# Two of 64 row gathers of the second edge loop moved from GpSimd to the DMA queues of ScalarE and SyncE

## What was changed

In rounds 0 to 47 GpSimd gathers 62 tiles; the last two tiles of the last group (`G[:, 15, 2]` and `G[:, 15, 3]`) are brought in row by row, 128 rows of one tile by SyncE's queue and 128 rows of the other by ScalarE's. Each of the two engines loads the tile's indices as one row, reads eight or ten of them at a time into registers and issues one DMA of 512 bytes per row. TensorE takes these two tiles first in the round's last pair and signals `rows_used` after them. ScalarE's copy of a pair's sums moves one step later in its program, behind the rows of the next step. SyncE loads types and places of both halves of a round at its start, ahead of its rows. The semaphores of the second load of x are those of the first.

```diff
+ACT_ROWS = (20, 20, 20, 20, 16, 16, 16, 0)
+SP_ROWS = (32, 32, 32, 32, 0, 0, 0, 0)
...
+def row_gather(eng, to, table, rows, at, n, size, top, landed):
+
+    for a in range(at, at + n, size):
+        regs = [eng.alloc_register(f"row{next(NUMBERS)}") for _ in range(size)]
+        eng.load(regs, rows[0:1, a:a + size])
+        for m, r in enumerate(regs):
+            v = eng.snap(r, min_val=0, max_val=top)
+            eng.dma_start(to[a + m:a + m + 1, :], table[bass.ds(v, 1), :]).then_inc(landed, 16)
+        for r in regs:
+            eng.free_register(r)
...
# SyncE
                         def step(i, q):
                             p = PPL * i + q
+                            last = isinstance(i, int) and i == L1I - 1
                             if q % QUAD == QUAD - 1 and not (isinstance(p, int) and p + PPL >= NPAIR):
                                 for n in range(q - QUAD + 1, q + 1):
-                                    sp.wait_ge(l1_gathered[n], 16 * 2 * GT * (i + 1))
-                                sp.nop(nofuse=True)
+                                    sp.wait_ge(l1_gathered[n], landed_in(i, n))
+                                    sp.nop(nofuse=True)
                                 indices(p + PPL - QUAD + 1, q - QUAD + 1)
-                            if q % OCT == 0:
-                                c, n = q // OCT, 2 * i + q // OCT
-                                if there(n - 2):
-                                    sp.wait_ge(hot_ready, OCT * (n - 2) + OCT)
+                            if q == 0:
+                                for c in range(2):
+                                    kinds(2 * i + c, c)
+                                if there(i - 1) and not last:
+                                    sp.wait_ge(rows_used, i)
                                     sp.nop(nofuse=True)
-                                sp.dma_start(typ[:, c, :], type_cols[:, bass.ds(n * TPI, TPI)]).then_inc(kinds_loaded[c], 16)
-                                sp.dma_start(relc[:, c, :], relc_tab[:, bass.ds(n * TPI, TPI)]).then_inc(kinds_loaded[c], 16)
+                            if SP_ROWS[q] and not last:
+                                if q % 2 == 0:
+                                    sp.wait_ge(sp_srcs[q // 2], 16 * (i + 1))
+                                    sp.nop(nofuse=True)
+                                row_gather(sp, G[:, GPL - 1, GT - 2, :], h2_tab, sp_rows, sum(SP_ROWS[:q]), SP_ROWS[q], 8, NP - 1,
+                                           sp_landed[q])
+                                if q % 2 == 1 and not (isinstance(i, int) and i == L1I - 2):
+                                    srcs(i + 1, q // 2)
...
# GpSimd
-                                for j in range(GT - beyond(GPL * i + s, GT)):
+                                for j in range(GT - beyond(GPL * i + s, GT) - others(i, s)):
...
# TensorE
-                            pe.wait_ge(l1_gathered[q], 16 * 2 * GT * (i + 1) - 16 * beyond(p, 2 * GT))
+                            pe.wait_ge(l1_gathered[q], landed_in(i, q))
+                            if q == PPL - 1 and others(i, GPL - 1):
+                                for n in range(4):
+                                    pe.wait_ge(act_landed[n], act_counts[n] * (i + 1))
+                                    pe.wait_ge(sp_landed[n], 16 * SP_ROWS[n] * (i + 1))
+                            tiles = [(u, j) for u in range(2) for j in range(GT)]
+                            if q == PPL - 1:
+                                tiles = tiles[-2:] + tiles[:-2]
...
+                                if q == PPL - 1 and n == 1:
+                                    ins.then_inc(rows_used, 1)
...
# ScalarE
                         def step(i, q):
                             p = PPL * i + q
+                            if ACT_ROWS[q] and not (isinstance(i, int) and i == L1I - 1):
+                                if q == 0 and there(i - 1):
+                                    act.wait_ge(rows_used, i)
+                                    act.nop(nofuse=True)
+                                if q == 0 or q == 3:
+                                    act.wait_ge(act_srcs[q // 3], 16 * (i + 1))
+                                    act.nop(nofuse=True)
+                                row_gather(act, G[:, GPL - 1, GT - 1, :], h2_tab, act_rows, sum(ACT_ROWS[:q]), ACT_ROWS[q],
+                                           ACT_ROWS[q] // 2, NP - 1, act_landed[q // 2])
+                                if q == 2 and not (isinstance(i, int) and i == L1I - 2):
+                                    srcs(i + 1, 0)
+                                if q == 6 and not (isinstance(i, int) and i == L1I - 2):
+                                    srcs(i + 1, 1)
+                            if there(p - 1):
+                                copy_sums(p - 1, (q + PPL - 1) % PPL)
+
+                        def copy_sums(p, q):
+
                             act.wait_ge(pair_done, p + 1)
                             nc.scalar.activation(A[:, q // OCT, :, q % OCT, :].rearrange("p b (u w) -> p b u w", u=2),
```

More of the change, by code:

```diff
@@ L3 @@
 from contextlib import ExitStack
+from itertools import count
 P = 128
@@ L21 @@
 BEHIND = 11
+NUMBERS = count()
+ACT_ROWS = (20, 20, 20, 20, 16, 16, 16, 0)
+SP_ROWS = (32, 32, 32, 32, 0, 0, 0, 0)
 def after(eng, sem, n):
@@ L27, in after, with gnn @@
         eng.wait_ge(sem, n)
+def row_gather(eng, to, table, rows, at, n, size, top, landed):
[7 more added lines that the diff above has]
+            eng.free_register(r)
 def there(k):
     return not (isinstance(k, int) and k < 0)
-def gnn(nc, x, dst, first, last, src_cols, dst_cols, next_cols, type_cols, w, W1, b1, W2, b2, U1, c1, U2, c2,
+def gnn(nc, x, dst, first, last, src_cols, src_flat, dst_cols, next_cols, type_cols, w, W1, b1, W2, b2, U1, c1, U2, c2,
         basis, comp_t, root, bias, out, n_edges):
@@ L820, in rows @@
                 return xa[:, k * CH:(k + 1) * CH, :]
-            x_again = [sem(f"x_again{n}") for n in range(NCH)]
             wts_loaded = sem("wts_loaded")
@@ L846, in _ @@
                     for k in range(NCH):
-                        sp.dma_start(rows(k), x_rows[:, k * CH:(k + 1) * CH, :]).then_inc(x_again[k], 16)
+                        sp.dma_start(rows(k), x_rows[:, k * CH:(k + 1) * CH, :]).then_inc(x_loaded[k], 16)
                     for k in range(NCH):
@@ L856, in _ @@
                     for k in range(NCH):
-                        pool.wait_ge(x_again[k], 16)
+                        pool.wait_ge(x_loaded[k], 32)
                         nc.gpsimd.tensor_tensor(rows(k), rows(k), c2b[:, :].unsqueeze(1).to_broadcast([P, CH, D]), ALU.add).then_inc(x_offset, 1)
@@ L969, in gnn @@
         l1_added = sem("l1_added")
+        act_landed = [sem(f"act_landed{n}") for n in range(4)]
+        act_srcs = [sem(f"act_srcs{n}") for n in range(2)]
+        rows_used = sem("rows_used")
+        sp_landed = [sem(f"sp_landed{n}") for n in range(4)]
+        sp_srcs = [sem(f"sp_srcs{n}") for n in range(2)]
         sum_sems = [l1_consts, l1_iota, consts_kept, *kinds_loaded, *l1_idx_loaded, *l1_gathered, types_hot, coef_step, hot_ready, sel_ready, pair_done,
-                    sums_copied, l1_added]
+                    sums_copied, l1_added, *act_landed, *act_srcs, rows_used, *sp_landed, *sp_srcs]
         def sum_edges(tag):
@@ L1005, in sum_edges, with others, landed_in @@
                 idxs = sb("idxs1", [P, GPL, GT], i32)
+                act_rows = sb("act_rows", [1, P], i32)
+                act_half = sum(ACT_ROWS[:3])
+                act_counts = [16 * sum(ACT_ROWS[2 * n:2 * n + 2]) for n in range(4)]
+                sp_rows = sb("sp_rows", [1, P], i32)
+                sp_half = sum(SP_ROWS[:2])
+                assert sum(ACT_ROWS) == P and sum(SP_ROWS) == P
+                def others(i, s):
+                    return 0 if isinstance(i, int) and i == L1I - 1 else 2 * (s == GPL - 1)
+                def landed_in(i, q):
+                    n = 2 * (q == PPL - 1)
+                    if isinstance(i, int) and i == L1I - 1:
+                        return 16 * (2 * GT * (i + 1) - n * i - beyond(PPL * i + q, 2 * GT))
+                    return 16 * (2 * GT - n) * (i + 1)
                 psA = ps("psA1", [P, BANKS, 2 * NB * W])
@@ L1040, in _, with kinds @@
                             indices(q, q)
+                        def kinds(n, c):
+                            if there(n - 2):
+                                sp.wait_ge(hot_ready, OCT * (n - 2) + OCT)
+                                sp.nop(nofuse=True)
+                            sp.dma_start(typ[:, c, :], type_cols[:, bass.ds(n * TPI, TPI)]).then_inc(kinds_loaded[c], 16)
+                            sp.dma_start(relc[:, c, :], relc_tab[:, bass.ds(n * TPI, TPI)]).then_inc(kinds_loaded[c], 16)
@@ L1042, in step, with srcs @@
+                        def srcs(i, h):
+                            a, b = ((0, sp_half), (sp_half, P))[h]
```

(31 more changed lines are left out.)

## The computation

```python
h = jnp.maximum(_layernorm(x), 0.0)
x = x + _L0_gnn_ref(h, edge_weight, src, dst, ...)          # segment_max of an MLP per edge
h = jnp.maximum(_layernorm(x), 0.0)
# second layer
W = (w_comp @ weight.reshape(B, I * O)).reshape(R, I, O)
proj = jnp.einsum('ni,rio->nro', h, W)
msg = proj[src, rel_type]
agg = jax.ops.segment_sum(msg, dst, num_segments=N)
x = x + jax.nn.relu(h @ root_weight + agg + bias)
```

## Baseline

| what | value |
|---|---|
| median of 3 runs | 8094.57 us (8094.14 to 8103.46) |
| the profiled execution, its own time | 8110.2 us |
| its span in the profile | 8108.4 us |
| GpSimd busy | 5956.2 us (73%) |
| TensorE busy | 5736.5 us (71%) |
| VectorE busy | 4084.3 us (50%) |
| ScalarE busy | 933.5 us (12%) |
| second loop, 4400 to 8000 us: GpSimd, TensorE, VectorE, ScalarE busy | 2722.2, 2219.9, 1467.1, 215.2 us |
| mean granted TensorE clock in that stretch | 0.78 |

### Its profile

One profiled execution on the slowest core, in us unless ns is written; L12 is line 12 of the kernel. 1 busy time (PEld: TensorE's weight loads), 2 busy tenths in 40 slices (PEclk: granted clock), 3 DMA queues, 4 the chain that ended last, 5 costly groups with the idle time before them and its releaser, 6 DMA issues. The chain is left out here.

```text
span 8108.4 us, 98556 instructions
## 1 busy us (share of the span) xinstructions
PE 5736.5 (71%) x23746; PEld 4016.0 (50%) x23746; DVE 4084.3 (50%) x6972; ACT 933.5 (12%) x1483; POOL 5956.2 (73%) x6275
## 2 busy tenths in 40 slices
PE   5888778778887787888776666666666666666666
PEld 4555555555555555555554444444444444444444
DVE  5655565655665656565544444444444444444444
ACT  3111111111111111111140000000000000000001
POOL 3777777777777777777657777777777777777775
PEclk8999998999999989888887777777777777777777
DMA  5333333333333333333331111111111111111112
GB/s 172 105 99 99 100 100 99 99 100 99 99 99 100 99 99 99 99 101 99 89 95 54 54 53 53 54 53 53 53 53 53 53 53 54 54 53 53 53 53 71
DMA packets 516289, 644.51 MB, mean 79 GB/s; under 512 B 212865, under 2 KB 339913, under 8 KB 515858
## 3 DMA queue, kind: packets, MB, share of 16 engines
q0 software_dynamic: 200000, 410.00, 18.2%
q1 hardware_dynamic: 303458, 227.39, 10.1%
q10 hardware_dynamic: 12768, 6.42, 0.3%
HBM read 615.14 MB, written 28.13 MB: 79 GB/s over the span
## 5 line engine op out<-in xcount | busy, mean ns | idle before, releaser
L561 POOL DMA_INDIRECT G<-p_tab,idxs x3125 | 2970.6, 951 | 972.6 <-issue 949.0
L1073 POOL DMA_INDIRECT hT<-h_tab,idxs x3125 | 2955.6, 946 | 961.3 <-issue 940.0
L674 DVE TENSOR_TENSOR_SCAN R<-mk,R,psM 128x512 f32<-128x512 bf16 x782 | 1000.9, 1280 | 1422.7 <-PE psM L596 1402.5
L1114 PE MATMUL psA<-S,hT 128*128 128x256 f32 x3136 | 1138.0, 542 | 795.7 <-DMA hT<-h_tab,idxs 795.7
L1114 PE MATMUL psA<-hT 128*128 128x256 f32 x3136 | 939.0, 466 | 679.7 <-DMA hT<-h_tab,idxs 674.3
L1114 PEld LDWEIGHTS psA<-S,hT 128*128 128x128 f32 x3136 | 874.5, 286 | 1058.8 <-issue 867.2
L1114 PEld LDWEIGHTS psA<-hT 128*128 128x128 f32 x3136 | 733.6, 240 | 924.6 <-issue 648.7
L587 PE MATMUL psZ<-ident,G 128*128 128x128 f32 x3128 | 508.7, 286 | 753.3 <-DMA G<-p_tab,idxs 753.1
L1179 DVE TENSOR_TENSOR thot<-typ,psK 128x256 f32<-128x256 int32 x98 | 41.3, 422 | 1916.3 <-DMA relc<-relc_tab 1916.3
L596 PE MATMUL psM<-Z,w 128*128 128x512 f32 x1564 | 953.4, 695 | 0.0
L649 ACT ACTIVATE Z<-psZ,b1c 128x512 f32<-128x512 f32 x782 | 538.0, 688 | 3354.7 <-PE psZ L592 3349.2
(11 more groups left out here) (88 smaller groups left out, 3121.1 us busy)
## 6 DMA issues: line engine op xcount, KB each, us to landing
mk<-marks SPq DMA_DIRECT2D x391, 256.0 KB
pl<-marks SPq DMA_DIRECT2D x391, 128.0 KB
G<-p_tab,idxs POOLq DMA_INDIRECT x3125
hT<-h_tab,idxs POOLq DMA_INDIRECT x3125, 2.5
Qw<-q_tab SPq DMA_DIRECT2D x782, 32.0 KB
xa<-in_x SPq DMA_DIRECT2D x28, 448.0 KB, 6.7
p_tab<-pr SPq DMA_DIRECT2D x14, 448.0 KB, 3.1
idxs<-in_src_cols SPq DMA_DIRECT2D x392, 8.0 KB, 1.6
```

The source lines that it names most:

```text
L561: pool.indirect_dma_start(G[:, r, j, :], None, p_tab, bass.IndirectOffsetOnAxis(ap=idxs[:, s, j:j + 1], axis=0)).then_inc(gathered[r], 16)
L674: nc.vector.tensor_tensor_scan(R[:, b, :], mk[:, r // 2, b * GE:(b + 1) * GE], psM[:, b, :], R[:, 1 - b, GE - 1:GE], ALU.add, ALU.max).the ...
L1073: pool.indirect_dma_start(G[:, s, j, :], None, h2_tab, bass.IndirectOffsetOnAxis(ap=idxs[:, s, j:j + 1], axis=0)).then_inc(l1_gathered[q], 16)
L1114: ins = nc.tensor.matmul(psA[:, b, u * NB * W:(u + 1) * NB * W], G[:, 2 * q + u, j, :], S[q // 2 % 2][:, q % 2, u * GT + j, :, :].rearrang ...
```

## Forecast, written ahead of the run

GpSimd's gathers were to stay the limit: 8094.6 - 120 = 7975 us, plus 5 us for rounds whose last rows come late, gave 7980 us, range 7965 to 8115 us.

## Measured

Faster: a run takes 0.7% less time than it did.

The changed kernel took 8049.19 us (median of 5 runs, 8012.08 to 8053.97) against 8094.57 us: a ratio of 0.993, interval 0.9918 to 0.9941. It is faster by 45 us, where 115 us were forecast. Its times fall into two groups, 8012 to 8017 us and 8049 to 8054 us; the profiled execution took 8016.6 us and lies in the lower one.

The account below looks back on a forecast made before the run.

Parts of the forecast that it names:

- GpSimd sets the pace and 120 us can be had: Second edge loop: GpSimd's gathers, one every 1.25 us, limit it; two fewer in each of 48 rounds save 120 us.
- one row costs 0.35 to 0.52 us: Single-row copies on SyncE and ScalarE: one issue estimated at 0.35 to 0.52 us, 45 to 67 us for a tile.
- ScalarE's copies and register loads cost 9 us together: ScalarE's round: eight copies of 0.6 us and the register loads, estimated at 9 us together, on top of the row issues.
- the early release gives both queues nearly a whole round: TensorE's early release of the two tiles leaves SyncE and ScalarE nearly all of a 77.5 us round for their rows.
- the 54 to 76 us that the prediction allowed for ScalarE's tile: ScalarE's round: 45 to 67 us of row issues plus 9 us; said to fit 77.5 us, barely at the upper end.
- SyncE fits: SyncE's round: 128 single-row copies, 45 to 67 us for its tile, were to fit in the round's 77.5 us.

## Looking back

### Why the prediction was right in direction and wrong in size

**The main cause.** ScalarE's register loads, not its DMA issues, made its round longer than GpSimd's. With only these loads changed, to 8, 8 and 4 indices in place of 10 and 10, the kernel took 7977 us, where the change as made took 8014 to 8053 us on the same chip. GpSimd then gathered every 1.249 us without waits, and a round took 77.2 us in place of 78.1. Counted from GpSimd's first gather, the two profiled executions differ by 40 us: 43 us in the 47 rounds with single rows, 5 us ahead of them, and 8 us won back behind them. This accounts for the lower of the two groups of times (near 8014 us); the 36 us to the upper one went with the same edit, as none of its four runs lay there, but no trace shows where they come from.

**That GpSimd sets the pace and 120 us can be had** was right as a floor: two gathers fewer in 48 rounds at 1.25 us each. The kernel with the shorter loads came to 7977 us, the 7980 us forecast. In the change as made GpSimd was no longer the limit, and only 45 us remained at the median.

**That one row costs 0.35 to 0.52 us** was right: 0.386 us on ScalarE, 0.419 us on SyncE, 49 us for ScalarE's tile.

**That ScalarE's copies and register loads cost 9 us together** is the step that failed. 14 loads took 19.4 us a round: of the loads of ten indices each group's first about 1.2 us and its second about 2.5 us, loads of eight 0.73 and 0.83 us. The first row after a load took 0.47 us instead of 0.22, another 3 us. The copies cost little, since a load runs beside them (the copy at 6062.17 us and the load at 6062.18 us). From first load to last row ScalarE needed 74.3 us: 49.4 for rows, 19.4 for loads, 3.4 for first rows, 2.1 for the rest. Nine us less eight copies of 0.6 us leave 4.2 us for 14 loads, or 0.3 us each. That is about what a load of one index takes, as the kernel before had shown on SyncE (ns min/median/max):

```profile
L526 SPq TENSOR_LOAD <-win x782: 269/426/477, 146.5 to 4005.4; - x196
```

No load of eight or ten stood in that trace, and a row of one index was no bound for them. The Trainium skill, page "DMA: Bandwidth & Descriptors", section "Latency and other measured facts", gives a tensor load a floor of about 600 ns and says that the compiler unrolls it by four to spread that. Here loads of one index stay below that floor, at 0.27 to 0.48 us; four took 0.59 us in the kernel with loads of 8, 8 and 4, and ten two to four times as much.

**That the early release gives both queues nearly a whole round** was too generous. After ScalarE's last row come 1.5 us to TensorE's start, 2.1 us for the two tiles, and the step back to the first load. These 3.8 us make 78.1 us of 74.3. The 74.3 us lie within the 54 to 76 us that the prediction allowed for ScalarE's tile and would have fitted alone; with the hand-over, put at next to nothing, they pass GpSimd's 77.4 us. With 5 us less of loads there is slack, and this hand-over costs nothing.

**ScalarE's late start** was not seen: its first rows begin 40 us after GpSimd's first gather, behind the root term. With the loads short it cost nothing: the last pair of round 0 began as late as 109 us after GpSimd's first gather, where GpSimd alone needs 81 us, and the kernel still ended 57.1 us after GpSimd's last gather began, against 56.1 us before the change. In the change as made, where ScalarE has no slack, it adds to the loss; by how much, no run shows.

**That SyncE fits** was right, but narrowly: its own round took 77.2 us, one microsecond less than ScalarE's 78.1 and 0.2 us less than GpSimd's 77.4. With GpSimd alone gathering round 0, SyncE lost 1.8 us a round just behind its loop's branch, set the pace at 79.0 us, and the kernel took 8031 us.

**What stays open.** The changed kernel's times lie in two groups some 36 us apart, which would be 0.8 us in each of 47 rounds, and the median of the first five runs lies in the upper one. The two kernels in which ScalarE sets the round (the change as made, and with half of SyncE's rows left out) show the groups; the one with short loads and the one paced by SyncE do not, in four runs each. All profiled executions of the former lie in the lower group, so the place of these 36 us was not seen. Why the second load of ten takes twice the first is open too. The 31 us that GpSimd waited for indices are a consequence: with half of SyncE's rows left out they vanished, and the span fell by 11 us only.

### What to carry to other kernels

When work goes from the limiting engine to queues with room, add up the queue's whole round: issues, the loads that fetch their addresses, and the hand-over back to the first issue. A plan that leaves 1.5 us of a 77.5 us round has no room for a hand-over of 3.8 us. Price an operation by a row of its own size: a load of one index took 0.3 to 0.5 us, one of ten 1.2 to 2.5 us. Where no row has that size, set a bound or measure it alone. And look into idle time that "issue" ends: on ScalarE it was the loads and rows that set the round.

### What the runs showed of the hardware that was not expected

- A load of indices into ScalarE's registers took 0.59 us for four, 0.73 to 0.83 us for eight, and about 1.2 or 2.5 us for ten; the dear ones followed at once on ten rows' issues. Why ten cost so much more than eight is not known. SyncE's loads of eight took 0.78 us.
- The first DMA issue after such a load took 0.47 us on ScalarE, the next ones 0.22 us.
- With the long row code in its loop, SyncE stood about 2.5 us after the loop's branch; before it was 0.24 us, and with half of its rows left out, and its loop shorter by them, 0.25 us. Instruction traffic grew from 0.34 to 4.23 MB with the change, and was 2.32 MB with half of SyncE's rows. The Trainium skill, page "Runtime: NRT & Kernel Launch", section "Instruction fetch mechanics", says that a taken branch out of the fetched window makes the engine wait for its code. The trace agrees in kind, with 2.5 us beside it.
